# Attention head sums by transfers over DRAM instead of TensorE transposes, and a new order of the loop

**Trace summary.** One profiled execution on the slowest core, in us unless ns is written; L12 is line 12 of the kernel. 1 busy time (PEld: TensorE's weight loads), 2 busy tenths in 40 slices (PEclk: granted clock), 3 DMA queues, 4 the chain that ended last, 5 costly groups with the idle time before them and its releaser, 6 DMA issues.

```text
span 681.6 us, 16769 instructions
## 1 busy us (share of the span) xinstructions
PE 622.1 (91%) x5543; PEld 343.6 (50%) x5543; DVE 561.8 (82%) x1358; ACT 463.7 (68%) x915; POOL 340.6 (50%) x659
## 2 busy tenths in 40 slices
PE   6978999999999999999999999999978889999960
PEld 3444433443434433435334343443258888999960
DVE  8878899999999998999999999999456944454675
ACT  1532688878777688677787776868847555666646
POOL 5972242342272468445258637247713577555540
PEclk9987799999999999999999999999879999999995
DMA  8897137501101101211101210100165678988946
GB/s 291 276 316 239 54 125 193 166 7 52 56 3 56 57 26 49 68 39 54 59 10 35 80 56 2 56 3 26 37 178 163 183 200 253 264 257 259 287 161 185
DMA packets 60037, 83.19 MB, mean 122 GB/s; under 512 B 9250, under 2 KB 38312, under 8 KB 59952
## 3 DMA queue, kind: packets, MB, share of 16 engines
q1 hardware_dynamic: 55632, 73.58, 36.0%
q0 software_dynamic: 4320, 8.53, 3.5%
HBM read 55.37 MB, written 26.77 MB: 121 GB/s over the span
## 4 chain that ended last, share of the span: by engine, by line
PE 52%; DVE 22%; SPq 8%; issue 5%; POOL 5%; DMA 4%; ACT 3%; ACTq 0%; POOLq 0%; DVEq 0%
DVE mx L1284 15%; PE banks L816 15%; PE banks L766 9%; PE banks L796 6%; PE banks L874 6%; PE banks L885 6%; SPq L560 3%; POOL xT_sb L1058 2%; PE banks L761 2%; PE banks L825 2%; DMA region<-pairs 2%; PE banks L854 1%; DMA stack_k<-x_sb 1%; ACT region L932 1%; PE banks L708 1%
## 5 line engine op out<-in xcount | busy, mean ns | idle before, releaser
L1284 DVE TENSOR_REDUCE mx<-banks 128x1 f32<-128x512 f32 (+3 forms) x640 | 363.3, 630 | 23.6 <-PE banks L766 19.7
L932 ACT ACTIVATE region<-banks 128x1024 f32<-128x1024 f32 (+3 forms) x256 | 206.4, 841 | 58.5 <-PE banks L796 49.1
L766 PE MATMUL banks<-region 64*128 64x512 bf16 (+3 forms) x768 | 181.0, 332 | 2.9 <-DVE mx L1284 1.5
L796 PE MATMUL banks<-region 64*128 64x512 bf16 (+3 forms) x768 | 155.3, 332 | 2.9 <-ACT region L932 1.1
L816 PE MATMUL banks<-region 128*32 128x512 f32 (+3 forms) x1024 | 114.5, 520 | 0.1
L932 ACT ACTIVATE cs_sb<-banks 128x1024 f32<-128x1024 f32 (+2 forms) x128 | 92.9, 760 | 25.6 <-PE banks L796 23.4
L1577 POOL DMA_INDIRECT results<-region,dest x71 | 70.1, 988 | 77.1 <-DVE region L1425 69.5
L1568 POOL TENSOR_SCALAR_AFFINE_SELECT region<-region 128x256 f32<-128x256 f32 x160 | 63.2, 408 | 56.5 <-ACT region L932 55.1
L761 PE MATMUL banks<-mask_sb,half_sb 64*128 64x128 bf16 (+1 forms) x384 | 82.7, 245 | 7.2 <-DVE mask_sb L1096 3.4
L766 PEld LDWEIGHTS banks<-region 64*128 64x128 bf16 x768 | 60.2, 96 | 56.4 <-DVE mx L1284 47.4
L1568 POOL TENSOR_SCALAR_AFFINE_SELECT cs_sb<-cs_sb 128x256 f32<-128x256 f32 x96 | 38.8, 413 | 98.8 <-ACT cs_sb L932 97.6
(11 more groups left out here) (204 smaller groups left out, 709.8 us busy)
## 6 DMA issues: line engine op xcount, KB each, us to landing
w1e<-in_w SPq DMA_DIRECT2D x71, 322.0 KB
region<-stack_q SPq DMA_DIRECT2D x64, 112.0 KB
region<-stack_k SPq DMA_DIRECT2D x32, 224.0 KB
region<-pairs SPq DMA_DIRECT2D x71, 66.0 KB
stack_q<-x_sb SPq DMA_DIRECT2D x8, 384.0 KB, 3.5
stack_k<-x_sb SPq DMA_DIRECT2D x8, 384.0 KB, 4.4
region<-results SPq DMA_DIRECT2D x6, 512.0 KB, 6.2
stack_q<-x_sb SPq DMA_DIRECT2D x8, 256.0 KB, 3.6
```

The lines of the kernel that those rows point to most:

```text
L766: last = mm(ring[:, bank, m * n:(m + 1) * n], qst[rows, v % NG, sb_ // 4, slot_, sb_ % 4 * P:(sb_ % 4 + 1) * P], kst[rows, v % NG, slot_, ...
L796: last = mm(score[:, slot_, par, 0:n], kst[rows, u % NG, slot_, j * P:(j + 1) * P], qst[rows, u % NG, c, slot_, s0 - c * CH:s0 - c * CH + ...
L932: nc.scalar.activation(probs[i % 6][:, :, 0:n], score[:, i % 2, :, 0:n], ACT.Exp, scale=SCALE).then_inc(exp_done, 1)
L1284: read(v.tensor_reduce(dst, src, AX.X, ALU.max, negate=True))
```

**Timings so far.**

| | before |
|---|---|
| median of three runs | 684.49 us |
| profiled execution, its own time | 683.33 us |
| span of its profile | 681.6 us |
| PE busy | 622.1 us (91%) |
| DVE (VectorE) busy | 561.8 us (82%) |
| ACT (ScalarE) busy | 463.7 us (68%) |
| POOL (GpSimd) busy | 340.6 us (50%) |
| mean granted clock of TensorE | 0.961 |
| store of 384 KB to DRAM, issue to landing | 3.5 us (stack_q), 4.4 us (stack_k) |

**Reference program.**

```python
Q, K, V = proj(W_Q), proj(W_K), proj(W_V)          # 4 x 16 x 1024 x 8
Q, K = rope(Q), rope(K)
attn = softmax(causal(Q @ K.T / sqrt(8)))
y = (attn @ V) in 4 x 1024 x 128, then @ W_O.T
x = layernorm(x + y)
gate = softmax(x @ Wg + bg); top 2 of 8, renormalised
f = sum over the 2 experts of gate * (gelu(x @ W1[e] + b1[e]) @ W2[e] + b2[e])
out = layernorm(x + f)
```

**Patch.** The sums of a unit (numerators and denominators of four heads, one row each) are stored to DRAM as they are (DW) and read back with the head index in the partitions (DD): the 128 numerator rows as the left operand of the output product, the 16 denominator rows laid over all partitions. VectorE takes the reciprocals (HR), these go to DRAM (DB) and come back repeated for the eight rows of a head (DC), and one multiplication (HN) makes the operand of WO. OT and T1, with their copies on ScalarE, are gone. For all batches but the last the norm's inverse root goes from VectorE to GpSimd. The letter strings are new, the opening has a string of its own, and the last batch's second half of heads, output product and norm are done between the first expert tiles. The strings of ORDER are left out of the diff.

```diff
...
-BEFORE = -4
-
-PADS = 2 * TL
+PADS = 3 * TL
...
-AHEAD = ("HN", "T1", "WO", "LNM")
+AHEAD = ("DD", "HR", "DB", "DC", "HN", "WO", "LNM")
...
+OF_HEADS = {"DD": "d", "HR": "i", "DB": "b", "DC": "g", "HN": "h"}
...
+OPENING = (
+    "aaaaaaaaaaaaaaasaaaaaaasaaaaaaakakakamaaaaaakrakkaqvq"
+)
...
-            [("HN", bt, 0), ("T1", bt, 0)], [("HN", bt, 1), ("T1", bt, 1)], [("WO", bt, 0)], [("WO", bt, 1)],
+            [("DD", bt, 0), ("HR", bt, 0)], [("DB", bt, 0), ("DD", bt, 1)], [("HR", bt, 1), ("DC", bt, 0)],
+            [("DB", bt, 1), ("HN", bt, 0)], [("DC", bt, 1)], [("HN", bt, 1), ("WO", bt, 0)], [("WO", bt, 1)],
...
+HEADS_AT = 1
...
-    norm = 1 + max(i for i, g in enumerate(chain) if g[0][0][0] == "LNA")
-    plan = {BEFORE: [e for g in chain[:norm] for e in g]}
-    for i, g in enumerate(chain[norm:]):
-        plan.setdefault(i // 2, []).extend(g)
+    chain = [e for g in groups for e in g if e[0][0] != "SC"]
+    plan = {-1: [], 0: [], 1: [], 2: [], 3: [], 4: [], 5: []}
+    for e in chain:
+        kind = e[0][0]
+        at = {"DD": -1, "DB": -1, "DC": -1, "HR": -1, "HN": HEADS_AT, "WO": HEADS_AT + 1, "LNM": HEADS_AT + 2, "LNV": HEADS_AT + 2,
+              "LNR": HEADS_AT + 3, "LNA": HEADS_AT + 3}.get(kind)
+        if at is not None:
+            plan.setdefault(at, []).append(e)
+    norm = 1 + max(i for i, g in enumerate(groups) if g[0][0][0] == "LNA")
+    for i, g in enumerate([g for g in groups[norm:] if g[0][0][0] != "SC"]):
+        plan.setdefault(HEADS_AT + 4 + i // 2, []).extend(g)
...
+            def raw_heads(bt, c):
+
+                if bt > 0:
+
+                    sp.wait_ge(ring_full, RING_OF[("WO", bt - 1, c)] + 1)
+                sp.wait_ge(ot_out[c], 16 * NG * (bt + 1))
+                rows = raw[bt % 2, c].rearrange("g (h r) n -> (g h) r n", h=GH)
+                sp.dma_start(den[:, c, :], rows[:, DK, :].rearrange("z (k n) -> z k n", k=DK)).then_inc(den_in[c], 16)
+                sp.dma_start(heads[:, c, :], rows[:, 0:DK, :]).then_inc(num_in[c], 16)
+
+            def inverse_rows(bt, c):
+
+                sp.wait_ge(rden_ready, 2 * bt + c + 1)
+                if bt > 0:
+
+                    sp.wait_ge(scale_in[c], 16 * bt)
+                sp.dma_start(inverse[c].rearrange("z (k n) -> z k n", k=DK), rden[:, c, :]).then_inc(inverse_out[c], 16)
+
+            def scale_rows(bt, c):
+
+                sp.wait_ge(inverse_out[c], 16 * (bt + 1))
+                if bt > 0:
+
+                    sp.wait_ge(heads_ready, 2 * (bt - 1) + c + 1)
+                sp.dma_start(scale[:, c, :], inverse[c].unsqueeze(1).broadcast_to([H, DK, CH])).then_inc(scale_in[c], 16)
+
             def visit(e, r):
-                if e[0] == "SW":
+                if e[0] == "DW":
+                    n = e[1]
+                    c, g, bt = n % 2, n // 2 % NG, n // 2 // NG
+                    sp.wait_ge(ot_ready, n + 1)
+                    if bt > 1 and g == 0:
+
+                        sp.wait_ge(num_in[c], 16 * (bt - 1))
+                        sp.wait_ge(den_in[c], 16 * (bt - 1))
+                    sp.dma_start(raw[bt % 2, c, g], ot[:, c, :]).then_inc(ot_out[c], 16)
+                elif e[0] == "DD":
+                    raw_heads(*e[1:])
+                elif e[0] == "DB":
+                    inverse_rows(*e[1:])
+                elif e[0] == "DC":
+                    scale_rows(*e[1:])
...
+                if t == 1:
+                    raw_heads(B - 1, 1)
+                elif t == 3:
+                    inverse_rows(B - 1, 1)
+                elif t == 4:
+                    scale_rows(B - 1, 1)
...
-                elif kind == "OT":
-                    n = e[1]
-                    pe.wait_ge(ot_ready, n + 1)
-                    for t in range(4):
-                        last = nc.tensor.transpose(ring[:, bank, t * P:(t + 1) * P],
-                                                   ot[:, n % 2, t * P:(t + 1) * P], id_sb[:, :])
-                    last.then_inc(ring_full, 1)
...
+                elif kind in ("WO", "T2"):
                     bt, c = e[1:]
-                    if kind == "T1":
+                    if kind == "WO":
 
                         pe.wait_ge(heads_ready, 2 * bt + c + 1)
-                    elif kind == "WO":
-                        wait_read(pe, ("T1", bt, c))
                     else:
                         pe.wait_ge(x1_done, 2 * bt + c + 1)
                     for t in range(4):
                         cols = slice(t * P, (t + 1) * P)
-                        if kind == "T1":
-                            last = nc.tensor.transpose(ring[:, bank, cols], attn[:, 4 * c + t, :], id_sb[:, :])
-                        elif kind == "WO":
-                            last = mm(ring[:, bank, cols], aT[:, c, cols], w_sb[:, 5, :], start=(t == 0), stop=True,
+                        if kind == "WO":
+                            last = mm(ring[:, bank, cols], heads[:, c, cols], w_sb[:, 5, :], start=(t == 0), stop=True,
                                       skip_group_check=True)
...
-                        act.wait_ge(ring_full, RING_OF[("OT", n - 2)] + 1)
+                        act.wait_ge(ot_out[n % 2], 16 * (n // 2))
                     nc.scalar.copy(ot[:, n % 2, :], pv[:, :]).then_inc(ot_ready, 1)
-                elif e[0] == "OT":
-
-                    n = e[1]
-                    c, g, bt = n % 2, n // 2 % NG, n // 2 // NG
-                    if bt > 0 and g == 0:
-                        act.wait_ge(heads_ready, 2 * bt - 1 + c)
-                    act.wait_ge(ring_full, r + 1)
-                    nc.scalar.copy(sums[:, c, :, g * GH:(g + 1) * GH, :],
-                                   ring[:, r % RING, :].rearrange("p (t h d) -> p t h d", t=4, h=GH)[:, :, :, 0:DK + 1]
-                                   ).then_inc(ring_read_act, 1)
...
+        def root_start(v, y, var, step, sync):
+
+            i32 = mybir.dt.int32
+            step(v.tensor_scalar(y.bitcast(i32), var.bitcast(i32), -0.5, float(0x5f3759df), ALU.mult, ALU.add))
+            sync()
+
+        def root_step(v, y, var, t, step, sync):
...
+        def pool_root_step(v, y, var, t, step, sync):
+
+            step(v.tensor_tensor(t, y, y, ALU.mult))
+            sync()
+            step(v.tensor_tensor(t, t, var, ALU.mult))
+            sync()
+            step(v.tensor_scalar(t, t, -0.5, 1.5, ALU.mult, ALU.add))
+            sync()
+            step(v.tensor_tensor(y, y, t, ALU.mult))
...
+                elif kind == "HR":
+                    bt, c = e[1:]
+                    if bt > 0:
+
+                        ve.wait_ge(inverse_out[c], 16 * bt)
+                    ve.wait_ge(den_in[c], 16 * (bt + 1))
+                    v.reciprocal(rden[:, c, :], den[:, c, :]).then_inc(rden_ready, 1)
                 elif kind == "HN":
                     bt, c = e[1:]
-                    wait_read(ve, ("OT", 2 * NG * (bt + 1) - 2 + c))
-                    if bt > 0:
-
-                        wait_read(ve, ("T1", bt - 1, c))
-                    v.reciprocal(rden[:, c, :, :], sums[:, c, :, :, DK]).then_inc(rden_ready, 1)
-                    ve.wait_ge(rden_ready, 2 * bt + c + 1)
-                    v.tensor_tensor(attn[:, 4 * c:4 * c + 4, :].rearrange("p t (h d) -> p t h d", h=H),
-                                    sums[:, c, :, :, 0:DK], rden[:, c, :, :].unsqueeze(3).broadcast_to([P, 4, H, DK]),
-                                    ALU.mult).then_inc(heads_ready, 1)
+                    ve.wait_ge(num_in[c], 16 * (bt + 1))
+                    ve.wait_ge(scale_in[c], 16 * (bt + 1))
+                    v.tensor_tensor(heads[:, c, :], heads[:, c, :], scale[:, c, :], ALU.mult).then_inc(heads_ready, 1)
...
+                    if kind != "LNM" and bt < B - 1:
+                        return
...
+                    elif kind == "LNR":
+                        sync()
+                        if half == 0:
+                            root_start(pp, rstd[:, :], dev[:, 1, :], step, sync)
+                        for _ in range(1 + half):
+                            pool_root_step(pp, rstd[:, :], dev[:, 1, :], nwt[:, :], step, sync)
...
```

More of the change, by code:

```diff
@@ L109, in diagonal @@
     return s0 == P * j
-AHEAD = ("HN", "T1", "WO", "LNM")
+AHEAD = ("DD", "HR", "DB", "DC", "HN", "WO", "LNM")
 DIAG = [sum(diagonal(i) for i in range(k + 1)) for k in range(NB)]
-OF_HEADS = {"HN": "h"}
+OF_HEADS = {"DD": "d", "HR": "i", "DB": "b", "DC": "g", "HN": "h"}
 ORDER = {
     "first": (
-        "qaaaqaapma qaqaa qqaapaa qqa qeaappaasraqa qapqaaa qpqaa qlapmaq qaapraqaa qpaqaa qpvqa "
-        "qapaqaso "
+        "aaa qaqaamr qaqaapa qaaqp qaapqaap qaeaqaa qapaqaa qaplswaq qaapamqa qaapaqaa qpaqa "
+        "qavrpqaa qqps "
@@ L129 @@
     ),
     "plain": (
-        "p qaeaaqaapma qaqaa qqaapaa qoqa qeaappaasraqa qapqaaa qpqaa qlapmaq qaapraqaa qpaqaa "
-        "qpvqa qapaqaso "
+        "aaa qaqapaemrw qaqaapa qaaqp qaapqaap qaeaqaa qapaqaa qaplswaq qaapamqa qaapaqaa qpaqa "
+        "qavrpqaa qqps "
     ),
```

(109 more changed lines are left out.)

18 lines of the change are left out of this document (3 added, 15 removed).

**Predicted.** TensorE and VectorE, tied by three PSUM banks, were taken to bound the loop, with VectorE becoming the limit. From 684.5 us, 15 for the loop and 1 for the end were subtracted, giving 668.5 us; range 660 to 680.

**After the run.** Slower: a run takes 1.4% more time than it did.

The changed kernel takes 695.5 us (median of 12 runs) against 684.2 us (median of 12 runs beside them): a ratio of 1.0137, 95% interval 1.0112 to 1.0163. The ratio leaves out the two slowest of the 12 runs, 699.6 and 1826.9 us, so it is lower than that of the medians. The kernel is slower; 668.5 us was forecast. Its profiled execution took 694.51 us, with a span of 692.8 us and a mean granted clock of 0.945 (0.961 before).

A forecast was written before the change was run, and what follows sets the result against it.

The forecast's parts named there:

- TensorE loses 23.4 us of transposes and the loop gets 15 us shorter: Attention loop: 23.4 us of transposes leave TensorE between 100 and 480 us; 90 us become 86.5, 15 us over 385.
- 5.5 were counted: Attention loop: transpose work taken from TensorE in each 90 us, leaving it busy 83.2 us.
- VectorE loses only 5 us with the norm's inverse root, which goes to GpSimd: a small term: Attention loop: only the root leaves VectorE, some 5 us, or 1.2 of each 90, leaving it busy 84.4.
- The transfers cost nothing in the likeliest case; at worst they delay the maxima that the second pass over the scores waits for, and the time is 696 us: Loop's in-order transfer queue: strongest contrary case, a quarter of 112 us delays QK's maxima; slower by over 1%: 0.09.
- the 696: Whole kernel: time in us in the contrary case, with 28 us lost against 16 gained.
- the 28 us of loss: Attention loop: a quarter of the eight half batches' 112 us of transfers, delaying the maxima QK waits for.
- the 16 of gain: Loop and end: the gain in us set against the 28 us lost in the contrary case.
- The end gains 1 us: Gap of 5.9 us from last PV to first expert tile: output product leaves, later loads allowed up to 5.4; 1 gained.
- The opening counts as zero: Opening ahead of the loop: its new order was counted as changing the time by zero.

**Why the prediction was wrong.**

The main cause of the slower time is the reciprocals' round trip through DRAM: it cost the attention loop 10.3 us and so ate what the rest of the change gained there. (The loop is the piece from the last maximum of the first unit of heads to the last copy of head sums, the end all that follows.) At the end of each batch VectorE waits in its order for denominators and repeated reciprocals, TensorE stops behind its unemptied banks, and the granted clock can fall to half behind that. With the trip alone taken out, and every reciprocal and multiplication kept on constant tiles, the loop fell from 424.7 to 414.4 us, and the ratio to the kernel before from 1.0137 to 1.0015 (0.9983 to 1.0047), some 8 us. That it comes out level and not faster is the second loss, the end: it was 184.7 us before, 193.0 after, and 190 to 197 in all kernels with the change.

- *TensorE loses 23.4 us of transposes and the loop gets 15 us shorter.* This step failed: the loop got 0.4 us shorter. TensorE's busy time did fall, by 3 to 4 us in windows of 90 where 5.5 were counted. But in the kernel before such work bought nothing: with three quarters of the transposes taken out and nothing else changed, 11.8 us of TensorE's busy time, the time was 0.9994 of it (0.9955 to 1.0033) and the loop 1.1 us shorter. A busy share of 98% did not show that TensorE set the pace.
- *VectorE loses only 5 us with the norm's inverse root, which goes to GpSimd: a small term.* Mis-sized. In the kernel without the trip, the root of three batches put back on VectorE lengthened the loop by 8.7 us, to 423.1, and the time to 690.8 us. It is a chain of dependent steps that holds up the maxima at a batch's end. Some 6 of the 8.7 us can be the 13.6 us of half clock behind these stops (an estimate: eight matmuls that take 1.16 us at the full clock took 2.08 us at half).
- *The transfers cost nothing in the likeliest case; at worst they delay the maxima that the second pass over the scores waits for, and the time is 696 us.* The sum had no term for the wait of the engine that uses the data. The trip cost 10.3 us of the loop: 4.8 us of waits for loads at VectorE's reciprocals and multiplications, and some 4.5 us (by the same estimate) for 10.2 us at half the clock. It was not the maxima: TensorE's matmuls of that pass waited 1.2 us for them, and 0.9 us with the trip gone; its weight loads waited 7.3 and 6.8 us, and nothing in the kernel before. Whether these waits, which stay without the trip, cost the loop anything is not shown. So 695.5 us lies beside the 696 by luck: neither the 28 us of loss nor the 16 of gain behind that figure was there.
- *The end gains 1 us.* It lost 8.3. The gap to the first tile stayed (5.6 us before, 6.2 after), since the list of tiles stood behind a reciprocal that waited 13.3 us, and the loads behind the last store. The list put ahead of that reciprocal took its stop away, but not the gap. The last half batch's products, norm and routing, done partly in that gap before, now stand between the tiles. The clock is a part: among the tiles 17.0 us passed at the half level, 6.8 before, worth some 4.5 us by that estimate. With the list moved the half clock was 6.8 us too, and the end still 189.9 us, 5.2 more than before. One stop of 2.3 us, ahead of the transposes of the normed rows, is shown as well; with them two tiles later it went, the first 40 tiles took 2.7 us less, and the time did not fall clear of the noise. What makes the rest stays open: dealing loads, list and routing anew, without the trip, left the end at 196.9 us, 20.5 of them at half clock ahead of the last tile.
- *The opening counts as zero.* No run speaks against it: the old order put back gave 697.1 us, and under the new order the opening ended at 71 us in three profiles and at 75 in four.

The likeliest story at first sight, that the loop had no gain to give because one engine was full, was wrong as well: without the trip the gain was there, 10.7 us. Most of it, 8.7 us, went again when the inverse root went back to VectorE. That the transposes have no share in it is not shown: the root was never moved in a kernel that kept them.

**What to carry to other kernels.**

Before an engine's work is counted as gain, take a part of that work out and leave the rest alone: one run showed that here, in the kernel before, these transposes were free. When data go round through DRAM, price the wait of the engine that consumes them in order: set the consuming instruction, and everything listed behind it, as late as the trip is long. A chain of tiny dependent instructions on the engine that drains a shared ring can cost more than its busy time: here 8.7 us of the loop for some 5 us, half clock included. Moving it away was the part of this change that is shown to pay.

**What the runs showed of the hardware.**

TensorE's clock fell though no single stop was long: in the 5.4 us before it fell at 401.4 us TensorE was busy 3.71 us, its longest stop there was 1.45 us, and 10.2 us at half the clock followed. At the second batch's end of the same execution TensorE had a stop of 1.45 us too, at 289.85 us, and the clock stayed full. In three other kernels with the trip the clock fell at the second batch's end as well (3.4 to 6.8 us) and at the third (6.8 us); in three without it, the root left on GpSimd, it stayed full from 85 to 465 us. A load of 32 KB from DRAM released its reader 2.27 us after its issue, and 5.2 us passed from that issue to that of the last of the half batch's four transfers, so such a row of transfers is not hidden behind a few instructions.
